# Key norms by 128 equal columns, interleaved 64-row products, one PSUM bank a head, the rms factor after the projection, and new instruction orders

**Trace summary.** The page is one execution under the profiler, slowest core; times in us unless marked ns, Lnnn a source line. Parts: engine busy times, 40 slices in busy tenths (PEclk is TensorE's granted clock), DMA queues, the critical chain, the costliest instruction groups (busy, mean ns, idle before and its releaser), DMA issues.

```text
span 855.8 us, 27313 instructions; the slowest of 8 cores (842.3 to 855.8 us)
## 1 busy us (share of the span) xinstructions
PE 756.0 (88%) x11270; PEld 661.0 (77%) x11270; DVE 663.7 (78%) x1684; ACT 624.0 (73%) x1563; POOL 190.8 (22%) x136
## 2 busy tenths in 40 slices
PE   3646789899999999999999999999999999799678
PEld 3545668788888888888788888888888888788467
DVE  4868868988888888889888979897979797642344
ACT  0425598879798979888888888888888888574031
POOL 0003131213131313131313131414141323100000
PEclk9877799999999999999999999999999999697669
DMA  7022222222222222222221213121313120003900
GB/s 191 25 74 48 77 52 77 51 63 65 63 64 63 65 63 64 63 65 63 65 63 47 81 31 97 32 97 27 100 27 101 22 67 20 17 8 90 272 16 7
DMA packets 112076, 55.26 MB, mean 65 GB/s; under 512 B 81712, under 2 KB 105648, under 8 KB 109904
## 3 DMA queue, kind: packets, MB, share of 16 engines
q1 hardware_dynamic: 111952, 53.51, 23.7%
HBM read 49.03 MB, written 4.46 MB: 62 GB/s over the span
## 4 chain that ended last, share of the span: by engine, by line
PE 68%; DVE 12%; ACT 7%; POOL 5%; issue 4%; DMA 3%; SPq 1%; POOLq 0%; DVEq 0%; ACTq 0%
PE bank L524 10%; PE bank L534 8%; PE bank L714 8%; PE bank L681 6%; PE bank L705 5%; PE bank L593 4%; POOL w_lo L1380 4%; PE bank L672 4%; PE bank L663 4%; PE bank L585 4%; PE bank L620 3%; DVE pg L1232 2%; PE bank L771 2%; DVE xg L1235 2%; PE bank L744 2%
## 5 line engine op out<-in xcount | busy, mean ns | idle before, releaser
L1198 DVE SCALAR_TENSOR_TENSOR cacc<-xpad,cw,cacc 128x1024 f32<-128x1024 f32 x96 | 149.1, 1554 | 3.0 <-ACT cacc L846 2.9
L1388 POOL TENSOR_TENSOR am<-am,lt 128x1024 f32<-128x1024 f32 x32 | 89.9, 2810 | 155.1 <-ACT am L866 155.1
L714 PE MATMUL bank<-st,kT 128*128 128x128 f32 x448 | 84.7, 315 | 18.3 <-DVE st L1286 18.2
L1272 DVE SCALAR_TENSOR_TENSOR rr<-bank,tab,vp 128x128 f32<-128x128 f32 x224 | 68.0, 345 | 37.8 <-PE bank L714 36.9
L1286 DVE SCALAR_TENSOR_TENSOR st<-st,tab,bank 128x128 f32<-128x128 f32 x192 | 58.0, 344 | 47.0 <-PE bank L705 47.0
L714 PEld LDWEIGHTS bank<-st,kT 128*128 128x128 f32 x448 | 66.3, 204 | 36.1 <-DVE st L1286 32.9
L524 PE MATMUL bank<-h_hi,w_hi 128*128 128x512 f32 x192 | 71.1, 452 | 25.6 <-POOL w_lo L1380 21.4
L866 ACT ACTIVATE am<-bank,sj 128x128 f32<-128x128 f32 x256 | 70.9, 387 | 22.0 <-DVE sj L1180 16.1
L845 ACT ACTIVATE xpad<-bank 128x512 f32<-128x512 f32 x96 | 58.8, 613 | 34.2 <-PE bank L524 33.1
L1073 DVE TENSOR_TENSOR_SCAN lt<-lt,cst 128x512 f32<-128x512 f32 x64 | 74.3, 1207 | 6.5 <-DMA lt<-decays 6.5
L705 PE MATMUL bank<-rr,gk 128*128 128x128 f32 x384 | 65.9, 296 | 4.3 <-DVE rr L1272 4.3
(11 more groups left out here) (219 smaller groups left out, 1784.3 us busy)
## 6 DMA issues: line engine op xcount, KB each, us to landing
lt<-decays SPq DMA_DIRECT2D x16, 1024.0 KB, 4.8
wq<-in_L_attn_W_qkvz SPq DMA_DIRECT2D x16, 768.0 KB, 4.5
wo<-in_L_attn_W_out SPq DMA_DIRECT2D x16, 256.0 KB, 2.9
diagonal_blocks<-am SPq DMA_DIRECT2D x128, 16.0 KB, 1.7
nt<-diagonal_blocks SPq DMA_DIRECT2D x16, 128.0 KB, 2.1
block_inverses<-xg SPq DMA_DIRECT2D x16, 128.0 KB, 1.7
xd<-block_inverses SPq DMA_DIRECT2D x128, 16.0 KB, 2.2
am<-in_L_ffn_we SPq DMA_DIRECT2D x2, 1024.0 KB, 9.1
```

The lines of the kernel that those rows point to most:

```text
L714: PE.matmul(KSB[:, C * h:C * (h + 1)], keys[:, c, :], st[:, h, :], start=True, stop=True).then_inc(ks_full.sem, 1)
L1198: V.scalar_tensor_tensor(out=cacc[1 + h][:, :], in0=xpad[1 + h][:, j:j + T], scalar=taps[:, 2 + h, j:j + 1], in1=cacc[1 + h][:, :], op0=AL ...
L1272: V.scalar_tensor_tensor(out=rr[:, h, :], in0=KSB[:, C * h:C * (h + 1)], scalar=tab[:, n, 0, h, c:c + 1], in1=vp[n % 2][:, c, h, :], op0=A ...
L1388: P.tensor_tensor(own, own, decay, ALU.mult).then_inc(am_ready.sem, 1)
```

**Timings so far.**

| | value |
|---|---|
| time, median of 3 runs | 856.48 us (853.77 to 881.02) |
| the profiled execution's own time | 857.57 us |
| its span on the slowest core (core 0) | 855.8 us |
| spans of the eight cores | 842.3 to 855.8 us |
| mean granted TensorE clock of core 0 | 0.919 |
| busy: PE, PE weight load | 756.0 us (88%), 661.0 us (77%) |
| busy: DVE, ACT, POOL | 663.7 us (78%), 624.0 us (73%), 190.8 us (22%) |

**Task.**

```python
h = _layernorm(x, axis=-1) * (1 + ca) + sa
qkvz = h @ W_qkvz
# q, k, v: causal convolution with 4 taps, then silu
q = _l2norm(q) * DK ** (-0.5)
k = _l2norm(k)
def step(S, inp):
    q_t, k_t, v_t, a_t, b_t = inp
    S = S * a_t[..., None, None]
    err = jnp.einsum('bhkv,bhk->bhv', S, k_t)
    v_new = (v_t - err) * b_t[..., None]
    S = S + k_t[..., None] * v_new[..., None, :]
    o = jnp.einsum('bhkv,bhk->bhv', S, q_t)
    return (S, o)
og = o * _silu(z)
og = og * jax.lax.rsqrt(jnp.mean(og * og, axis=-1, keepdims=True) + EPS) * norm_weight
attn = og.reshape(Bv, Tv, VDIM) @ W_out
```

**Change tried.**

- Key norms: each of the eight products of squared keys with ones has 128 equal result columns and not one. The results overlap at a stride of 54 columns in one bank, and the first column of each is kept.
- u1, the second-level products of a group: the three 32-row products of a unit follow each other, where all of one kind came ahead of all of the other.
- z and t, the 64-row products: four fills (z and t of each half of the units) become three. In the middle one the z of the second half alternates with the t of the first half.
- State steps: a bank a head and not a bank a kind of product. VectorE's r and st wait for each head's product by itself.
- The factor of the rms norm: ScalarE's scaling of the gated output (o3) is gone. The two heads' output products go to separate columns, and VectorE adds each to the sum with its factor, in two operations where there was one.
- Orders: all slot tables are new, and the first and last pair have their own.

```diff
...
 PE_SLOTS = {
-    "gate_rows": (66,), "decays_turned": (66,), "products_turned": (105,), "k": (43, 44), "v0": (70, 74),
-    "nk": (97,), "kk": (102, 120), "v1": (122, 133), "qz": (142,), "kq": (156,), "vt": (175, 178, 179, 184),
-    "y0": (206, 213), "kt": (218, 230), "u0": (221, 224), "y1": (229, 238), "u1": (241, 254), "z": (256, 263),
-    "t": (265, 280), "g": (275, 281, 285, 297), "xo": (304,), "gr": (300, 316, 328, 336, 342, 362, 374),
-    "ks": (309, 320, 333, 338, 344, 368, 375), "qs": (376,), "pu": (379,), "ot": (414,), "wo": (426,),
+    "gate_rows": (-218,), "decays_turned": (-24,), "products_turned": (76,), "k": (49, 57), "v0": (67, 71),
+    "nk": (95,), "kk": (100, 116), "v1": (121, 133), "qz": (142,), "kq": (160,), "vt": (175, 178, 178, 181),
+    "y0": (210, 210), "kt": (204, 239), "u0": (230, 231), "y1": (231, 247), "u1": (245, 254), "z0": (253,),
+    "zt": (262,), "t1": (279,), "g": (270, 281, 289, 290), "xo": (298,), "gr": (297, 314, 330, 335, 344, 359, 365),
+    "ks": (307, 318, 333, 337, 351, 362, 369), "qs": (375,), "pu": (378,), "ot": (394,), "wo": (436,),
+    "k@0": (-7, -1), "v0@0": (38, 92), "nk@0": (98,), "kk@0": (103, 107), "v1@0": (118, 119), "qz@0": (125,),
...
@@ -91,7 +125,8 @@
 def order(slots):
 
     parts = [(n * SLOTS + at, n, i, name, j) for n in range(NP) for i, (name, ats) in enumerate(slots.items())
-             if n == 0 or name not in FIRST for j, at in enumerate(ats)]
+             if "@" not in name and (n == 0 or name not in FIRST)
+             for j, at in enumerate(slots.get(f"{name}@{n}", ats))]
     return [(n, name, j) for _, n, _, name, j in sorted(parts)]
 
...
+NORM = 54
...
-        A_RING, I_RING, KSB, GRB, OB = bank[0:2], bank[2:5], bank[5], bank[6], bank[7]
+        A_RING, I_RING, STEP, OB = bank[0:2], bank[2:5], bank[5:7], bank[7]
...
@@ -582,7 +620,7 @@
                     b = fill(n, name)
                     sqk_ready.need(pe, n, 1)
                     for c in range(NC):
-                        last = PE.matmul(b[:, c:c + 1], sq_k[:, c, :], ones, start=True, stop=True)
+                        last = PE.matmul(b[:, NORM * c:NORM * c + C], sq_k[:, c, :], bc(ones, [128, C]), start=True, stop=True)
                     last.then_inc(full["nk"].sem, 1)
                 elif name == "kk":
 
...
@@ -651,39 +689,45 @@
                     b = fill(n, name, j)
                     y1_done.need(pe, n, j + 1)
                     xt_turned.need(pe, n, j + 1)
-                    blocks(b, 0, j, turned_block, block(yc), (QB, HB + QB))
-                    blocks(b, 256, j, block(yc), turned_block, (HB + QB,), -QB).then_inc(full["u1"].sem, 1)
-                elif name == "z":
-
-                    b = fill(n, name, j)
-                    p_done.need(pe, n, j + 1)
-                    xf_copied.need(pe, n, j + 1)
                     for i in range(UG):
-                        u = UG * j + i
-                        last = PE.matmul(b[HB:C, HB * i:HB * (i + 1)], a[0:HB, u, HB:C], xf[0:HB, u, 0:HB],
-                                         start=True, stop=True)
-                    last.then_inc(full["z"].sem, 1)
-                elif name == "t":
-
-                    b = fill(n, name, j)
-                    z_done.need(pe, n, j + 1)
+                        u, at = UG * j + i, QB * i
+                        for p in (QB, HB + QB):
+                            PE.matmul(b[p:p + QB, at:at + QB], turned_block(u, p), block(yc)(u, p), start=True, stop=True)
+                        last = PE.matmul(b[HB:HB + QB, 256 + at:256 + at + QB], block(yc)(u, HB + QB),
+                                         turned_block(u, HB + QB), start=True, stop=True)
+                    last.then_inc(full["u1"].sem, 1)
+                elif name in ("z0", "zt", "t1"):
+
+                    b = fill(n, name)
+                    zs = {"z0": 0, "zt": 1}.get(name)
+                    ts = {"zt": 0, "t1": 1}.get(name)
+                    if zs is not None:
+                        p_done.need(pe, n, zs + 1)
+                        xf_copied.need(pe, n, zs + 1)
+                    if ts is not None:
+                        (z0_done, zt_done)[ts].need(pe, n, 1)
+                    rows = slice(0, HB) if name == "zt" else slice(HB, C)
                     for i in range(UG):
-                        u = UG * j + i
-                        last = PE.matmul(b[HB:C, HB * i:HB * (i + 1)], xt[HB:C, u, :], yc[HB:C, u, :],
-                                         start=True, stop=True)
-                    last.then_inc(full["t"].sem, 1)
+                        cols = slice(HB * i, HB * (i + 1))
+                        if zs is not None:
+                            u = UG * zs + i
+                            last = PE.matmul(b[HB:C, cols], a[0:HB, u, HB:C], xf[0:HB, u, 0:HB], start=True, stop=True)
+                        if ts is not None:
+                            u = UG * ts + i
+                            last = PE.matmul(b[rows, cols], xt[HB:C, u, :], yc[HB:C, u, :], start=True, stop=True)
+                    last.then_inc(full[name].sem, 1)
                 elif name == "g":
 
                     b = fill(n, name, j)
                     km_done.need(pe, n, 4)
-                    t_done.need(pe, n, j // 2 + 1)
+                    (zt_done, t1_done)[j // 2].need(pe, n, 1)
                     for u in history(j):
                         last = PE.matmul(b[:, C * (u % 4):C * (u % 4 + 1)], xf[:, u, :], km[:, u, :], start=True, stop=True)
                     last.then_inc(full["g"].sem, 1)
                 elif name == "xo":
 
                     b = fill(n, name)
-                    t_done.need(pe, n, 2)
+                    t1_done.need(pe, n, 1)
                     amq_ready.need(pe, n, 1)
                     for h in range(2):
                         last = PE.matmul(b[:, C * h:C * (h + 1)], xf[:, NC * h + OWN, :], amq[n % 3][:, h, :],
@@ -699,19 +743,17 @@
                             g_done.need(pe, n, 2 * h + 1)
                             vp_done.need(pe, n, 1)
                             if h == 0:
-                                st_ready.need(pe, n - 1, 2 * OWN)
+                                r_ready.need(pe, n - 1, 2 * OWN)
                         if c == 4 and h == 0:
                             g_done.need(pe, n, 4)
-                        PE.matmul(GRB[:, C * h:C * (h + 1)], gk[n % 2][:, NC * h + c, :],
+                        PE.matmul(STEP[h][:, C:2 * C], gk[n % 2][:, NC * h + c, :],
                                   rr[:, h, :] if c else vp[n % 2][:, c, h, :], start=True, stop=True).then_inc(gr_full.sem, 1)
                 elif name == "ks":
 
                     c = j + 1
-                    if c == 1:
-                        r_ready.need(pe, n - 1, 2 * OWN)
                     for h in range(2):
                         st_ready.need(pe, n, 2 * (c - 1) + h + 1)
-                        PE.matmul(KSB[:, C * h:C * (h + 1)], keys[:, c, :], st[:, h, :], start=True, stop=True).then_inc(
+                        PE.matmul(STEP[h][:, 0:C], keys[:, c, :], st[:, h, :], start=True, stop=True).then_inc(
                             ks_full.sem, 1)
                 elif name == "qs":
 
...
@@ -741,7 +783,7 @@
                     ogt_ready.need(pe, n, 1)
                     wo_in[n % 3].need(pe, n // 3, 16)
                     for h in range(2):
-                        last = PE.matmul(OB[:, 256:512], ogt[:, h, :], wo[n % 3][:, h, :], start=(h == 0), stop=(h == 1))
+                        last = PE.matmul(OB[:, D * h:D * (h + 1)], ogt[:, h, :], wo[n % 3][:, h, :], start=True, stop=True)
                     last.then_inc(wo_full.sem, 1)
 
             for n, name, j in order(PE_SLOTS):
...
@@ -931,13 +973,15 @@
 
                     xt_turned.need(act, n, j + 1)
                     A(xt[HB:HB + QB, group(j), QB:HB], units(b, 256, HB, QB, QB), ACT.Copy).then_inc(p_done.sem, 1)
-                elif name == "z":
-                    b = filled(n, name, j)
-                    A(yc[HB:C, group(j), :], units(b, 0, HB, HB, HB), ACT.Copy, scale=-1.0).then_inc(z_done.sem, 1)
-                elif name == "t":
-
-                    b = filled(n, name, j)
-                    A(xf[HB:C, group(j), 0:HB], units(b, 0, HB, HB, HB), ACT.Copy).then_inc(t_done.sem, 1)
+                elif name in ("z0", "zt", "t1"):
+                    b = filled(n, name)
+                    if name != "t1":
+                        g = group(0 if name == "z0" else 1)
+                        last = A(yc[HB:C, g, :], units(b, 0, HB, HB, HB), ACT.Copy, scale=-1.0)
+                    if name != "z0":
+                        g = group(0 if name == "zt" else 1)
+                        last = A(xf[HB:C, g, 0:HB], units(b, 0, 0 if name == "zt" else HB, HB, HB), ACT.Copy)
+                    last.then_inc({"z0": z0_done, "zt": zt_done, "t1": t1_done}[name].sem, 1)
                 elif name == "g":
                     gr_full.need(act, n - 2, 2 * OWN)
```

(70 more changed lines are left out.)

**Estimate beforehand.** TensorE was taken to bound the kernel, busy 96.48 of 100 us in the steady part, with DVE and ACT some ten per cent behind. The sum was 856 - 19 - 13 - 6 + 10 = 828 us, range 806 to 852.

**After the run.** New time over old: 0.933, so faster.

The kernel after takes 794.84 us (median; 793.89 to 805.54), the kernel before 855.12 us on the same chip: ratio 0.933, interval 0.923 to 0.943. The profiled execution's slowest core spans 792.6 us (before 855.8).

A forecast was written before the change was run, and what follows sets the result against it.

The forecast's parts named there:

- the rival: New orders add waits between engines, TensorE idles more, clock falls every pair: about 875 us; slower by over 2%, chance 0.09.
- Overlap of the 64-row products: z of one half and t of the other overlap on TensorE, halving half of their 76.5 us: 19 us off.
- Overlap of the 32-row products: New u1 order on TensorE counted as nothing, since two of its three products share rows.
- The clock: Once a pair TensorE's granted clock dips, costing up to 27 us; norms with 128 columns remove half: 13 us off.
- Waits for the state: TensorE's state products wait 18.3 us on st; waits by head remove a third: 6 us off.
- Given back: Longer waits on DVE and ACT, now nearer to their limit, give back some 10 us.

**Why the prediction fell short.**

The prediction said 828 us with a range down to 806; 794.84 was measured. Its direction was right and its sum was not.

- **The step that failed: the new orders had no term.** The sum was made of overlapped products, a higher clock, shorter waits for the state, and 10 us given back to longer waits on VectorE and ScalarE. The orders stood only in the rival, as the way to a slower kernel. They are the largest part of the outcome. With the tables of before and everything else new the kernel took 827.6 us, so the tables are worth 33 of the 60 us: 1.8 us in each pair (42.1 to 40.3) and 6 us in the drain, the stretch from the last pair's key squares to the experts. Three things in the traces go with them: TensorE's wait for the split weights falls from 25.7 to 3.2 us, VectorE's large additions and GpSimd's operations collide less (17.7 us of VectorE time), and TensorE is 95.6% busy in the steady part and not 94.1%. How much each of the three is worth stays open. Two runs that moved only the key projections did not tell: put back early in the new tables they cost 50 us, put late in the old ones 30 us, and both times another wait arose (at the query product, at the second-level products) and the granted clock fell with it.
- **Overlap of the 64-row products, forecast 19 us.** The mechanism is as forecast: the two middle fills (the z of the second half and the t of the first) take 1.07 us together, interleaved. The size was not: the forecast set each of them at its full length, and in the kernel before these two already overlapped at their seam (1.82 us and not 2.14), so 12 us of TensorE time went. With them one after the other again the kernel took only 6.7 us more. That time saved on TensorE is worth nearly its length was assumed and not tried on the kernel before; in the kernel after, where VectorE and ScalarE are over 90% busy, it does not hold.
- **Overlap of the 32-row products, forecast nothing, as two of the three read the same rows.** Wrong in the mechanism: a fill went from 1.03 to 0.63 us. In the old order the records of one block alone start 32 ns apart (13 of them in 0.57 us, the last one's 0.19 included); in the new one three neighbours take 33 ns (48 records start within 0.51 us), so all three overlap. Right in the price: undone, it costs 1.6 us. The Trainium skill, page "TensorEngine Tiling (Array Packing)", section "Key Properties", says that different tiles can load weights and multiply in parallel; the trace agrees for two that share their rows and write different ones.
- **The clock, forecast 13 us, half of the dip.** All of the dip went: the clock between 200 and 500 us is 1.00 and was 0.97. The wider norm products alone in the kernel before gave 12.5 us and the full clock. So the size of the term is right by luck: the whole dip, priced at 27 us, is worth less than half of that where it was tried. Nor are the norm products the dip's only cause: with one column in the kernel after the clock stayed as it was and the time rose by 0.7 us, and it also held with all old products in the new orders. Over the drain the clock rose from 0.77 to 0.93, in a stretch that the forecast left out; the drain got 21 us shorter, of which the last pair's own order makes 3.
- **Waits for the state, forecast 6 us.** TensorE's idle time before those products fell by 3 us, 18.3 to 15.2. What the bank a head is worth, and the rms factor after the projection, was not tried alone.
- **Given back, forecast 10 us.** Real, and larger for the products: undone one at a time, their 25 us of TensorE time cost 8.3 us (6.7 and 1.6), and undone together, with the norms at one column as well, 13.2 us (808.1 us).

The main cause, then: the new instruction orders, 33 of 60 us, when they are the last to be added. The other 27 us are those of the whole remaining change under the old orders (855 to 828), of which the wider norm products by themselves give 12.5. With the old products and everything else new the kernel takes 808 us, so undoing the products costs 13. Orders and products undone singly make 46 of the 60 us. The other 14 are not settled: they can be the bank a head and the moved factor, or what orders and products each give without the other. That parts do stand in for each other is shown for the norm products alone, 12.5 us under the old orders and 0.7 under the new.

The 28 us of the forecast's sum are by chance close to the 27 that all but the orders gave; the terms inside were not.

**What to carry to other kernels.**

In a kernel whose engines are all 85 to 95 per cent busy, a static order is a cause of its own: give it a term, and bound it by the idle time and the collisions of every engine, not only of the busiest. Price a saving by undoing it in the final kernel as well as by adding it to the first: for the wide norm products the two gave 0.7 and 12.5 us. Measure a saving on the timeline, from the first record to the next product, as the busy time of two groups that overlap does not show it. And don't judge one entry of an order by itself: the wait that it removes may be the cheaper one.

**What the runs showed of the hardware.**

- The granted clock fell to 0.50, the 1.2 GHz level, behind idle time of TensorE: behind 4 us with 1.96 us busy in the kernel after with the key projections early, behind 4 us with 1.43 us busy in the kernel with the old orders and the key projections late, and in both the low level came while it was busy again. It also fell with next to no idle time: in the kernel before TensorE is recorded as busy for 7.91 us of the 8 ahead of 404 us, with transposes, 128- and 64-column products and the one-column norms, and was then at 0.50 for some 3 us. Eight records of key products took 1.80 us there and not 1.06. With 128 equal columns in the norms, under the same orders, the clock stayed at 1.00. A busy share in the profile does not show that the clock will hold.
- Three 32-row products in a row, two of which read the same 32 rows, overlap: 48 records start within 0.51 us, against 0.91 us in order of kind.
- An addition of VectorE with two operands in SBUF, 128x1024, takes 1.28 us alone and 2.31 us when it starts under a GpSimd subtraction of 2.17 us. It ends 1.08 us after GpSimd's end, at 327.00. The Trainium skill, page "SBUF — State Buffer", section "Who interferes with whom", says that a VectorE instruction with two SBUF inputs contends with a GpSimd one that reads SBUF, and calls the pair of ports that they share an exclusive lock; the trace agrees on the contention, and 1.08 us, somewhat less than the whole tap of 1.28, fits a tap that had nearly all of its work left.
